# First loads in another order, X of group 0 in four transfers, and LoRA loads awaited by group

## The diff under test

The load order of SyncE becomes w0_down, X of group 0 in four transfers of one chunk each with a semaphore of its own, w0_up, w0_ffn, X of group 1, w0_out. TensorE runs the down-product of group 0 first, waiting for each chunk just before its product, and the product of w0_up and w0_ffn after it. The LoRA loads count on one semaphore per group, and `lora1(g)` waits for its own. GpSimd's load of w1 waits for all four chunks. ScalarE's exponential of the layer-1 gate moves behind its first-layer work.

```diff
@@ -200,8 +200,10 @@
         above = lora1_b[:].rearrange("p b f -> p (b f)").bitcast(BF16).rearrange("p (u h j w) -> p u h j w", u=2, h=2, j=C)
 
         x_in = [sem(f"x_in{g}") for g in range(G)]
-        w0_in, w0o_in, ids_in, small_in = sem("w0_in"), sem("w0o_in"), sem("ids_in"), sem("small_in")
-        w1_in, lora_in, b1_in, w1s_in = sem("w1_in"), sem("lora_in"), sem("b1_in"), sem("w1s_in")
+        x0_in = [sem(f"x0_in{c}") for c in range(C)]
+        down_in, w0_in, w0o_in, ids_in, small_in = sem("down_in"), sem("w0_in"), sem("w0o_in"), sem("ids_in"), sem("small_in")
+        w1_in, b1_in, w1s_in = sem("w1_in"), sem("b1_in"), sem("w1s_in")
+        lora_in = [sem(f"lora_in{g}") for g in range(G)]
         w2_in, w2g_in, w3_in, tab_in = sem("w2_in"), sem("w2g_in"), sem("w3_in"), sem("tab_in")
         stored = sem("stored")
         pool_step = sem("pool_step")
@@ -286,17 +288,18 @@
         @block.sync
         def _(sp):
 
+            sp.dma_start(w0_down[:], a["w0_down"]).then_inc(down_in, 16)
+            for c in range(C):
+                sp.dma_start(X[:, c, toks[0]], a["x"][:, c, toks[0]]).then_inc(x0_in[c], 16)
             sp.dma_start(w0_up[:], a["w0_up"]).then_inc(w0_in, 16)
             sp.dma_start(w0_ffn[:], a["w0_ffn"]).then_inc(w0_in, 16)
-            sp.dma_start(w0_down[:], a["w0_down"]).then_inc(w0_in, 16)
-            for g in range(G):
-                sp.dma_start(X[:, :, toks[g]], a["x"][:, :, toks[g]]).then_inc(x_in[g], 16)
+            sp.dma_start(X[:, :, toks[1]], a["x"][:, :, toks[1]]).then_inc(x_in[1], 16)
             sp.dma_start(w0_out[:], a["w0_out"]).then_inc(w0o_in, 16)
 
             for b in range(B):
                 slot = sp.value_load(a["ids1"][b:b + 1].rearrange("(a n) -> a n", a=1), min_val=0, max_val=SLOTS - 1)
-                sp.dma_start(lora1_a[:, b, :], a["lora1_a"][bass.ds(slot, 1)].rearrange("a p n -> p (a n)")).then_inc(lora_in, 16)
-                sp.dma_start(lora1_b[0:R, b, :], a["lora1_b"][bass.ds(slot, 1)].rearrange("a r f -> r (a f)")).then_inc(lora_in, 16)
+                sp.dma_start(lora1_a[:, b, :], a["lora1_a"][bass.ds(slot, 1)].rearrange("a p n -> p (a n)")).then_inc(lora_in[b // T], 16)
+                sp.dma_start(lora1_b[0:R, b, :], a["lora1_b"][bass.ds(slot, 1)].rearrange("a r f -> r (a f)")).then_inc(lora_in[b // T], 16)
             sp.dma_start(w2_base[:], a["w2_base"]).then_inc(w2_in, 16)
             sp.dma_start(w2_up[:], a["w2_up"]).then_inc(w2_in, 16)
             sp.dma_start(w2_ffn[:], a["w2_ffn"]).then_inc(w2_in, 16)
@@ -344,7 +347,8 @@
             pool.dma_start(thr[:], on_all(a["thr"], LV)).then_inc(tab_in, 16)
             pool.dma_start(delta[:], on_all(a["delta"], LV)).then_inc(tab_in, 16)
             pool.dma_start(zero_pt[:], on_all(a["zero_pt"], LV)).then_inc(tab_in, 16)
-            pool.wait_ge(x_in[0], 16)
+            for c in range(C):
+                pool.wait_ge(x0_in[c], 16)
             pool.dma_start(w1[:], a["w1"]).then_inc(w1_in, 16)
 
             pool.wait_ge(tab_in, 48)
@@ -375,13 +379,14 @@
                 return last
 
 
-            pe.wait_ge(w0_in, 48)
-            product(bank[7][:, 0:E0 * R + E0], [(w0_up[:, c, :], w0_ffn[:, c, :]) for c in range(C)]).then_inc(fold0_mm, 1)
-
-
             def down0_product(g):
-                pe.wait_ge(x_in[g], 16)
-                product(bank[g][:], [(w0_down[:, c, :], X[:, c, toks[g]]) for c in range(C)]).then_inc(down0_mm, 1)
+                if g:
+                    pe.wait_ge(x_in[1], 16)
+                for c in range(C):
+                    if g == 0:
+                        pe.wait_ge(x0_in[c], 16)
+                    last = pe.matmul(bank[g][:], w0_down[:, c, :], X[:, c, toks[g]], start=(c == 0), stop=(c == C - 1))
+                last.then_inc(down0_mm, 1)
 
             def ffn0_product(g):
                 pe.wait_ge(down0_done, g + 1)
@@ -405,13 +410,17 @@
             def lora1(g):
 
                 pe.wait_ge(upd_done[0], (g + 1) * C)
+                pe.wait_ge(lora_in[g], 16 * 2 * T)
                 for t in range(T):
                     b = g * T + t
                     last = product(bank[2 + g][0:R, t * P:(t + 1) * P],
                                    [(lora1_a[:, b, c * R:(c + 1) * R], X[:, c, tile_of(g, t)]) for c in range(C)])
                 last.then_inc(lora1_mm, 1)
 
+            pe.wait_ge(down_in, 16)
             down0_product(0)
+            pe.wait_ge(w0_in, 32)
+            product(bank[7][:, 0:E0 * R + E0], [(w0_up[:, c, :], w0_ffn[:, c, :]) for c in range(C)]).then_inc(fold0_mm, 1)
             ffn0_product(0)
             down0_product(1)
             pe.wait_ge(const_made, POOL_CONSTS)
@@ -421,7 +430,6 @@
             pe.wait_ge(hidT_done[0], 1)
             for c in range(C):
                 update0(0, c)
-            pe.wait_ge(lora_in, 16 * 2 * B)
             lora1(0)
 
             pe.wait_ge(w1_in, 16)
@@ -661,9 +669,6 @@
             act.dma_start(ids0_i[:], on_all(a["ids0"], B)).then_inc(ids_in, 16)
             act.dma_start(ids2_i[:], on_all(a["ids2"], B)).then_inc(ids_in, 16)
 
-            act.wait_ge(small_in, 64)
-            act.activation(eg[:], gate1[:], ACT.Exp, scale=-1.0).then_inc(act_step, 1)
-
             def down0_out(g):
                 act.wait_ge(down0_mm, g + 1)
                 act.activation(down0[:, toks[g]], bank[g][:], ACT.Copy).then_inc(down0_done, 1)
@@ -685,6 +690,8 @@
             down0_out(1)
             turned(0, 0, hidT, E0 * R)
             exp(ex[:, 1, :, 0:E0], lg_s[:, 1, :, 0:E0])
+            act.wait_ge(small_in, 64)
+            act.activation(eg[:], gate1[:], ACT.Exp, scale=-1.0).then_inc(act_step, 1)
 
             def lora1(g):
                 act.wait_ge(lora1_mm, g + 1)
```

## What the kernel has to compute

```python
# layer 0: a LoRA adapter chosen per batch, then 4 small experts, top 2 of them
Bx  = einsum('bni,bri->bnr', x, L0_B[ids0])        # w0_down
c0  = einsum('bnr,bor->bno', Bx, L0_A[ids0])       # w0_up
logits = c0 @ Wr.T;  mid = einsum('tf,erf->ter', c0, A)     # w0_ffn
x = x + sum_e softmax(top2(logits))[e] * (mid[e] @ B[e].T) * 4      # w0_out
# layer 1, cond: c1 = x @ W.T + b + (x @ lora_A[slot_b]) @ lora_B[slot_b] * 2
# layer 1, ffn: RMS norm, logits, 50 Sinkhorn iterations on a 4x4 matrix per token,
#               mixing of four streams of 128 features, one branch product
x = x + ffn1(c1)
...   # layers 2 and 3: LoRA experts, attention-like weights, quantisation, top 1
```

## Where the time went without the edit

| | before |
|---|---|
| median of the runs | 333.94 us |
| profiled execution, its own time / its span | 334.21 us / 332.5 us |
| TensorE busy | 289.0 us (87%) |
| VectorE busy | 258.5 us (78%) |
| ScalarE / GpSimd busy | 115.6 us (35%) / 51.1 us (15%) |
| mean granted TensorE clock | 0.933 |
| a LoRA load (`lora1_b`, 32 KB), issue to landing | 2.3 us, median of 8 |
| X of a group (1,024 KB), issue to landing | 9.1 us (group 0, issued at 2.20), 12.8 us (group 1, issued at about 2.9) |
| TensorE waiting, up to 110 us | 7.2 us for w0_down, 5.9 us for a LoRA load, 2.2 us for X |
| VectorE waiting, 20 to 130 us | 21.4 us at one place, before the norm of group 0, for ScalarE's squares |

### Its profile

How to read it: one execution, slowest core, us unless ns; L and a number is a source line. 1 busy time by engine, 2 the same in 40 slices (tenths; PEclk the granted TensorE clock), 3 DMA queues, 4 the chain that set the end, 5 groups by cost and what they waited for, 6 DMA issues and landing times. The chain is left out here.

```text
span 332.5 us, 4430 instructions
## 1 busy us (share of the span) xinstructions
PE 289.0 (87%) x1328; PEld 164.9 (50%) x1328; DVE 258.5 (78%) x1070; ACT 115.6 (35%) x265; POOL 51.1 (15%) x88
## 2 busy tenths in 40 slices
PE   1784899989998999999879998696959999987995
PEld 1341554535456657554974743345627444453452
DVE  1037800398888999999999889999999799688656
ACT  1020023206322581622900100005579465555500
POOL 8100000000000000000000000006347534490000
PEclk9998799857996999999999999799878999999899
DMA  4921940000000000000000000000000000273006
GB/s 170 281 83 34 400 166 0 0 0 3 1 0 0 3 0 1 2 1 0 1 2 0 0 3 1 0 0 0 0 3 0 1 0 0 75 221 87 3 0 252
DMA packets 7976, 14.91 MB, mean 45 GB/s; under 512 B 3096, under 2 KB 3240, under 8 KB 7568
## 3 DMA queue, kind: packets, MB, share of 16 engines
q1 hardware_dynamic: 6432, 11.84, 10.2%
q0 software_dynamic: 1232, 2.78, 3.3%
q10 hardware_dynamic: 288, 0.01, 0.0%
HBM read 9.38 MB, written 2.10 MB: 35 GB/s over the span
## 5 line engine op out<-in xcount | busy, mean ns | idle before, releaser
L1082 DVE RECIPROCAL sk_r<-sk_s 128x16 f32<-128x16 f32 x196 | 42.3, 239 | 2.4
L1078 DVE TENSOR_REDUCE sk_s<-Pm 128x16 f32<-128x64 f32 x196 | 42.0, 237 | 2.4
L1086 DVE TENSOR_TENSOR Pm<-Pm,sk_r 128x64 f32<-128x64 f32 x196 | 38.8, 220 | 2.4
L357 POOL TENSOR_SCALAR w_base<-c,d_inv 128x512 f32<-128x512 f32 x4 | 3.1, 768 | 213.9 <-DVE c L1173 213.9
L573 PE MATMUL bank<-X,fold_base 128*128 128x512 f32 x64 | 30.6, 623 | 3.7 <-DVE lg L1158 3.7
L374 PE MATMUL bank<-w_ffn,w_base 128*128 128x512 f32 (+1 forms) x96 | 31.4, 486 | 0.0
L437 PE MATMUL bank<-w,X 128*128 128x512 f32 x64 | 30.5, 604 | 0.0
L544 PE MATMUL bank<-fold_base,X 128*128 128x512 f32 x64 | 28.4, 592 | 0.0
L1105 DVE SCALAR_TENSOR_TENSOR mixed<-c,H,mixed 128x128 f32<-128x128 f32 x96 | 26.3, 341 | 0.0
L374 PEld LDWEIGHTS bank<-w_ffn,w_base 128*128 128x128 f32 x96 | 15.9, 191 | 15.3 <-issue 15.3
L573 PEld LDWEIGHTS bank<-X,fold_base 128*128 128x128 f32 x64 | 12.7, 199 | 20.5 <-issue 15.9
(11 more groups left out here) (215 smaller groups left out, 501.5 us busy)
## 6 DMA issues: line engine op xcount, KB each, us to landing
w_ffn<-in_w_ffn SPq DMA_DIRECT2D x1, 2304.0 KB, 11.8
X<-in_x SPq DMA_DIRECT2D x2, 1024.0 KB, 10.9
out_x<-c SPq DMA_DIRECT2D x8, 256.0 KB, 2.1
w<-in_w POOLq DMA_DIRECT2D x1, 1024.0 KB, 7.9
w_base<-in_w_base SPq DMA_DIRECT2D x1, 1024.0 KB, 5.1
mixed<-w_base SPq DMA_DIRECT2D x16, 64.0 KB, 2.7
mixed<-w_base POOLq DMA_DIRECT2D x16, 64.0 KB, 2.4
w_gate<-in_w_gate SPq DMA_DIRECT2D x2, 272.0 KB, 10.4
```

Of the source, the lines that this page charges most:

```text
L357: pool.tensor_scalar(level[v], X3[:, n % C, toks[n // C]], d_inv[:, v:v + 1], ROUND, ALU.mult, ALU.add).then_inc(pool_scaled, 1)
L1078: dve.tensor_reduce(sk_s[:, g], src, X_AXIS, ALU.add).then_inc(sk_step[g], 1)
L1082: dve.reciprocal(sk_r[:, g], sk_s[:, g]).then_inc(sk_step[g], 1)
L1086: dve.tensor_tensor(Pm[:, g], Pm[:, g], sk_r[:, g].unsqueeze(2 if by_col else 3).broadcast_to([P, T, NS, NS]), ALU.mult).then_inc(sk_step[ ...
```

## Expected

TensorE was taken as bound by arrivals where the change acts. Group 0's LoRA product starting 7.0 us earlier, plus 1.2 us from a fuller clock, gave 333.9 - 8.2 = 325.7 us, range 322.7 to 328.7.

## On the chip

Change in run time: -2.4%.

With the change the kernel takes 325.62 us (four runs, 325.12 to 326.48) against 333.75 us for the kernel before, run again with it (four runs, 332.94 to 334.19). The ratio is 0.9755, 95% interval 0.9719 to 0.9791. In a second set of runs, all on one chip, the same pair gave 326.08 us (six runs, 323.91 to 327.71) against 334.70 us, ratio 0.9740 (0.9702 to 0.9777). Each ratio is estimated, with its interval, from the fast runs and isn't the quotient of the two medians beside it; the two differ by up to half a per cent.

A forecast was written before the change was run, and what follows sets the result against it.

The forecast's parts named there:

- The LoRA product of group 0 starts when its X is updated, near 27.3: TensorE, LoRA product of group 0: starts near 27.3 instead of 34.33, 7.0 us earlier, the first products' gain included.
- the forecast's 2.3: LoRA loads of group 0's four batches: all issued by 20.4, each landing in about 2.3 us.
- The earlier first products bring 1.8 us net: First layer on TensorE: logit product 2.2 us earlier, perhaps half a microsecond given back by group 1's X; net 1.8 us.
- forecast at 16.2: Logit product of group 0: starts near 16.2, 2.2 us earlier, behind the fold and VectorE's masking.
- the 6.8 that the forecast allowed: Down-product of group 0: starts at about 7, outlasts the arrival of X's other quarters, ends near 13.8.
- forecast to give back half a microsecond: X of group 1: issued later, shares with w1, wanted near 17; may give back half a microsecond.
- The forecast's own terms, 2.2 less 0.5: First products: 2.2 us from the earlier logit product, less half a microsecond for X of group 1.
- Without the wait the granted clock stays near full in that product: LoRA product of group 0: clock near full instead of 0.71, so 5.05 us become about 3.8.
- the forecast's 1.2 us: LoRA product of group 0: gain from the granted clock staying near full, 1.2 us more.
- From there the start moves everything: After group 0's LoRA product: TensorE continuously busy to 62 us, VectorE's normalisation chain waiting for it; whole gain of 8.2 us kept.
- The way to the other side: Granted clock at 0.50 near 68 us for some 17 us more: costs 8.5 us, ends at 334.3; chance of slower 0.02.

## Review

### Why the prediction held, and where one of its steps did not

The kernel before took 333.75 us, the changed one 325.62 us: 8.13 us less, where 8.2 us was forecast. **The main cause is the wait of TensorE for the last of 16 LoRA loads.** With the LoRA waits split by group and nothing else changed, the kernel took 327.15 us against 334.70 us before and 326.08 us for the whole change on the same chip: 7.55 of 8.62 us. In a profile of it the LoRA product started 5.38 us earlier than before (28.95 against 34.33) and took 1.38 us less, at the full granted clock. The rest of the change, the new order of the first loads and products above all, would be the other 1.1 us or so. The intervals of those two kernels overlap (0.9747 to 0.9801 and 0.9702 to 0.9777), so the size of that remainder isn't settled. Much of the scatter goes with the granted clock: the six runs of the changed kernel go from 323.91 us at a mean of 0.963 to 327.71 us at 0.941, those with the LoRA waits alone from 326.05 us at 0.963 to 327.81 us at 0.942. The moved exponential of ScalarE and the later load of w1 were not tested apart from the order. Before, that exponential ran at 12.54 and ScalarE then idled 5.00 us for the down-product, so it was not in the way.

- *The LoRA product of group 0 starts when its X is updated, near 27.3.* It started at 27.00 and, in a second profile, at 27.50. Before, its four batches' loads were all issued by 20.4 us (the slowest took 9.3 us to land and not the forecast's 2.3, which changed nothing, as it was among the first issued), X was updated at 29.13, and the last load of the other group, issued at 31.48, held it until 34.33.
- *The earlier first products bring 1.8 us net.* The logit product (the one with `fold0`) was forecast at 16.2 and started at 15.26, since the down-product took 5.87 us rather than the 6.8 that the forecast allowed, more than the 6.36 us measured before, and the product of w0_up and w0_ffn ran in 1.00 us. Group 1's X, forecast to give back half a microsecond, arrived at 17.09, a wait of 0.74 us. The update of X was then complete at 26.94 (26.25 + 0.69) instead of 29.13: 2.2 us; in the second profile it was 1.7 us. The forecast's own terms, 2.2 less 0.5, give 1.7. The same early products with the LoRA loads awaited together as before took 336.48 us against 334.75 us, because the last load was issued at 34.54 instead of 31.48. The two parts therefore don't simply add up: the load order can pay only once the LoRA wait is split.
- *Without the wait the granted clock stays near full in that product, and 5.05 us become about 3.8.* **This step failed as a rule**, though its number came out: 3.67 us at a granted clock of 1.00 in both profiles of the changed kernel. With the LoRA waits split alone, TensorE idled only 0.78 us ahead of the LoRA product, and the clock fell to 0.50 all the same in one profile (product 5.33 us) and not in the other (3.67 us). The changed kernel with X of group 0 in one transfer did the same, 5.33 and 3.67 us. So after a gap of 0.78 us this product takes 1.7 us more or less from one execution to the next, and that the forecast's 1.2 us came out is in part luck. Only after the old wait of 5.92 us, and after one of 10.13 us, with the loads of both groups awaited in the new order, did the product start at 0.50 in every profile, and there is one of each (5.05 and 5.41 us). What decides between the two outcomes after the short gap was not tested. The Trainium skill, "TensorE: Matmul & The Clock Gate", Part 1, says that with one or two busy cores the gate knows a half and a full rate and nothing between. The traces agree: 0.50 or 1.00 in every stretch of 1 us in which it didn't change. The same part of the Trainium skill says that the activity monitor's window runs on by itself and doesn't restart with the kernel, so that the moment of a change varies between runs of one kernel. Two outcomes for one kernel fit that and don't prove it.
- *From there the start moves everything.* It did: 8.72 us at the first base product, 8.56 us at the first base product of group 1, 9.1 us at the end of the span. In the second profile it was 8.21 us at the first base product and 7.6 us at the end, since a fall of the clock at 162.8 us took 1.67 us back. VectorE's wait ahead of group 0's norm shrank from 21.4 to 14.9 us, and the norm still waited for TensorE's work.
- *The way to the other side, the clock at 0.50 for longer.* It didn't come about. The forecast feared 17 us more at the half rate, 8.5 us of time (325.7 + 8.5 is 334.2, where it has 334.3). The fall that stood near 64.5 us before came near 56.4 us, and the clock was back at full near 70.0 us instead of 78.2 us: about 13.7 us at the half rate in both. In the second profile it lasted from 57.0 to 67.2 us, 10.2 us. The fall kept its place in the work and got no longer.

### What to carry to other kernels

Where one semaphore counts loads for several consumers, find the last load that the first consumer really needs: here it was issued 11 us before the one that released it, and a wait per group gave most of the gain without moving a byte. Before loads are put ahead of others on one queue, look at what stands at its end and who waits for that; here the new order alone cost 1.7 us. A load cut in pieces started its consumer 1.44 us earlier here, but that lead lasted only until the next load that the same engine needed.

### What was unexpected of the hardware

- The granted clock fell to 0.50 in the midst of busy work. Stretches of 1 us of the kernel before, then of the changed kernel. The columns are start and end, length, busy time of TensorE, of its weight loads, of VectorE, ScalarE and GpSimd, granted clock, DMA share and GB/s:

```profile
62.00:63.00 1.00, 0.27 (x2) 0.10 (x2) 0.00 (x0) 0.76 (x2) 0.00 (x0) 1.00 0.00 0
64.00:65.00 1.00, 1.00 (x5) 0.46 (x3) 0.83 (x6) 0.19 (x1) 0.00 (x0) 0.76 0.00 0
65.00:66.00 1.00, 1.00 (x6) 1.00 (x7) 0.86 (x5) 0.00 (x0) 0.00 (x0) 0.50 0.00 0
...
78.00:79.00 1.00, 1.00 (x10) 0.73 (x7) 0.86 (x5) 1.00 (x4) 0.00 (x0) 0.92 0.03 8
```

```profile
53.00:54.00 1.00, 0.48 (x2) 0.00 (x0) 0.00 (x0) 0.48 (x1) 0.00 (x0) 1.00 0.00 0
56.00:57.00 1.00, 1.00 (x8) 1.00 (x8) 0.83 (x6) 0.00 (x0) 0.00 (x0) 0.69 0.00 0
57.00:58.00 1.00, 1.00 (x3) 0.62 (x3) 0.95 (x3) 0.00 (x0) 0.00 (x0) 0.50 0.00 0
...
70.00:71.00 1.00, 1.00 (x6) 0.58 (x5) 0.90 (x4) 1.00 (x4) 0.00 (x0) 0.98 0.00 0
```

In both, TensorE had one gap of 0.73 us, was busy again at full rate, and was halved 1.6 and 2.2 us after the end of the gap. The same gap and the same fall were there in all eight profiles, 1.1 to 2.9 us apart. After the equally short gap of 0.78 us ahead of group 0's LoRA product the clock fell in two of six profiles. Whether the gap or the short products around it bring the fall was not tested.
- At the start of the kernel the first product of 128x512 took 1,190 ns in the changed kernel and a later one 592 ns, although the profile shows a granted clock of 1.00 for all of them. The eight down-products of group 0 took 5.29 to 6.38 us in the profiles, depending on when the pace doubled. So the granted clock as shown can't be trusted for these first products.
- The loads issued first were slow to land: 5.4 us for w0_down (256 KB) when issued third, at 1.73, and 3.8 us when issued first, at 0.82, against 1.8 to 2.4 us for a LoRA load (32 KB, medians). Size, place in the queue and time were not separated. From one pair of LoRA loads to the next SyncE took about 2.7 us or more, slot number included (19.57 to 22.27 in the kernel before), and this pace sets when the last one is issued.
